# Router logits as a 385th value column, values before keys, and 128-column score weights

**Profile.** The page is one execution under the profiler, slowest core; times in us unless marked ns, Lnnn a source line. Parts: engine busy times, 40 slices in busy tenths (PEclk is TensorE's granted clock), DMA queues, the critical chain, the costliest instruction groups (busy, mean ns, idle before and its releaser), DMA issues. The chain is left out here.

```text
span 2030.4 us, 51154 instructions
## 1 busy us (share of the span) xinstructions
PE 1843.6 (91%) x22162; PEld 1135.5 (56%) x22162; DVE 1227.7 (60%) x2535; ACT 772.6 (38%) x1242; POOL 409.1 (20%) x473
## 2 busy tenths in 40 slices
PE   5999999999558988988988983999999999999999
PEld 2566666666435666666666652555555555555554
DVE  5777777777575666665666545555555555554554
ACT  3455454554234444444444323223222222222221
POOL 3565665656410100100100000000000000000000
PEclk9999999999769999999999986999999999999999
DMA  3112212121120111111111005011111111111100
GB/s 102 55 44 70 71 46 73 49 66 39 50 102 17 40 56 33 54 42 33 63 33 33 32 17 176 32 47 48 47 47 46 46 46 48 66 65 54 47 16 32
DMA packets 88954, 105.77 MB, mean 52 GB/s; under 512 B 25651, under 2 KB 88246, under 8 KB 88758
## 3 DMA queue, kind: packets, MB, share of 16 engines
q1 hardware_dynamic: 88758, 102.87, 15.8%
HBM read 65.11 MB, written 37.75 MB: 51 GB/s over the span
## 5 line engine op out<-in xcount | busy, mean ns | idle before, releaser
L885 ACT ACTIVATE mlp_act<-mlp_u_ps,mlp_u_bias,mlp_u_scale 128x512 f32<-128x512 f32 x192 | 149.2, 777 | 519.0 <-PE mlp_u_ps L1074 519.0
L963 DVE TENSOR_SCALAR mlp_act_high<-mlp_act,mlp_act_scale 128x512 f16<-128x512 f32 x192 | 93.4, 486 | 357.5 <-ACT mlp_act L885 271.2
L1091 PE MATMUL mlp_y_ps<-mlp_w_high,mlp_act_high 128*128 128x384 f16 x768 | 250.4, 326 | 1.3 <-DVE mlp_w_low L955 1.3
L1093 PE MATMUL mlp_y_ps<-mlp_w_high,mlp_act_low 128*128 128x384 f16 x768 | 250.4, 326 | 0.0
L1092 PE MATMUL mlp_y_ps<-mlp_w_low,mlp_act_high 128*128 128x384 f16 x768 | 250.4, 326 | 0.0
L1073 PE MATMUL mlp_u_ps<-mlp_zT_low,mlp_w_high 128*128 128x512 f16 x576 | 219.3, 381 | 0.0
L1072 PE MATMUL mlp_u_ps<-mlp_zT_high,mlp_w_high 128*128 128x512 f16 x576 | 219.3, 381 | 0.0
L1074 PE MATMUL mlp_u_ps<-mlp_zT_high,mlp_w_low 128*128 128x512 f16 x576 | 219.2, 380 | 0.0
L965 DVE SCALAR_TENSOR_TENSOR mlp_act_low<-mlp_act,mlp_act_scale,mlp_act_high 128x512 f16<-128x512 f32 x192 | 144.3, 751 | 6.8
L840 POOL TENSOR_SCALAR mlp_minus_mean<-mlp_mean_var 128x4 f32<-128x4 f32 x16 | 3.7, 234 | 660.9 <-DVE mlp_mean_var L928 660.9
L278 POOL TENSOR_TENSOR gnn_scores<-gnn_scores,gnn_row_max 128x768 f32<-128x768 f32 x64 | 94.3, 1474 | 167.7 <-DVE gnn_row_max L477 167.7
(11 more groups left out here) (347 smaller groups left out, 5050.7 us busy)
## 6 DMA issues: line engine op xcount, KB each, us to landing
gnn_x_in<-in_x_dram SPq DMA_DIRECT2D x16, 768.0 KB, 4.6
x_dram<-gnn_x_out SPq DMA_DIRECT2D x16, 768.0 KB, 4.5
mix_x_in<-x_dram SPq DMA_DIRECT2D x16, 768.0 KB, 6.0
h_dram<-mix_h_out SPq DMA_DIRECT2D x16, 768.0 KB, 4.3
mlp_h_in<-h_dram SPq DMA_DIRECT2D x16, 768.0 KB, 4.5
mlp_x_in<-x_dram SPq DMA_DIRECT2D x16, 768.0 KB, 7.0
out_dram<-mlp_out SPq DMA_DIRECT2D x16, 768.0 KB, 8.2
mlp_w_staging<-in_L_ffn_W_dram SPq DMA_DIRECT2D x6, 768.0 KB, 8.5
```

The source lines that it names most:

```text
L885: s_.activation(act32[:, c % 2, :], u_ps[c % BANKS][:], ACT.Gelu, bias=ubias[:, c:c + 1], scale=us[:, 0:1]).then_inc(gelu_done, 1)
L1091: mm(y, ah[:, c % RING, tk], w2h[:, c, :], start=c == 0, stop=False)
L1093: last = mm(y, al[:, c % RING, tk], w2h[:, c, :], start=False, stop=c == FC - 1)
```

**Timings so far.**

| | before |
|---|---|
| time, median of 3 | 2028.18 us |
| profiled execution | 2032.23 us, span 2030.4 us |
| TensorE (PE) busy | 1843.6 us, 91% |
| VectorE (DVE) busy | 1227.7 us, 60% |
| ScalarE (ACT) busy | 772.6 us, 38% |
| mean granted TensorE clock | 0.966 |

**Computes.**

```python
normed = _ln(hidden_states, g1, b1)
scores = jax.nn.sigmoid(jnp.einsum('bld,d->bl', normed, Wr) + br)      # router
_, idx = jax.lax.top_k(-scores, k)                                     # the 10 lowest of 64
q = (normed @ Wq + bq).reshape(b, l, H, dh)                            # used for picked rows only
kk = (normed @ Wk + bk).reshape(b, l, H, dh)
v = (normed @ Wv + bv).reshape(b, l, H, dh)
logits = jnp.einsum('blhd,bmhd->bhlm', q, kk) / jnp.sqrt(jnp.float32(dh))
probs = jax.nn.softmax(logits, axis=-1)
ctx = jnp.einsum('bhlm,bmhd->blhd', probs, v).reshape(b, l, d)
attn_out = ctx @ Wo + bo
pooled = jnp.einsum('bl,bld->bd', scores / (jnp.sum(scores, axis=1, keepdims=True) + 1e-06), normed)
mix_out = (normed + scores[..., None] * pooled[:, None, :]) @ Wm + bm
h = hidden_states + jnp.where(attn_mask[..., None], attn_out, mix_out)
```

**Change tried.** The values of a step (four products) are now projected ahead of its keys (three). The router's weights become column 385 of the value weights, so the logits of a tile come out beside its values, and the 36 single-column matmuls of `log_of` go. VectorE reads the logits from the value bank, one tile at a time. The score product takes 128 columns of the queries as its stationary operand, in place of 120. The orders of all three engines are rearranged: `spread` runs after `turn_p`, the logits and the sigmoid after the values, `lists` before the last `kv_low`, the normalisation of the next step earlier on ScalarE and VectorE.

```diff
-        GSTEP = KC * ROWQ + KC * PICK
+        GSTEP = KC * P + KC * PICK
+        wvh, wvl = a.sb("wv_high", [P, KC, D + 1], F16), a.sb("wv_low", [P, KC, D + 1], F16)
-        ORDER = (K, V, Q, M, O)
+        ORDER = (V, K, Q, M, O)
...
# ScalarE, body
                 if proj:
                     nT_out(nx, 2)
-                    score_exp(nx)
                     kv_high(nx, 0)
+                if norm:
+                    for t in range(TILES):
+                        first_norm(ah, t)
+                if proj:
                     kv_high(nx, 1)
                 if norm:
                     for t in range(TILES):
-                        first_norm(ah, t)
+                        z_high(ah, t)
...
                 if proj:
                     kv_high(nx, 3)
+                if proj:
+                    score_exp(nx)
...
# VectorE, kv_low of a value tile
+                    if n == 0:
+                        reach(dve, sexp_done, s)
+                    v.tensor_scalar(lgb[:, n:n + 1], ps[:, D:D + 1], wrs[:, 1:2], lgc0[:, 0:1], ALU.mult, ALU.add)\
+                        .then_inc(lgb_done, 1)
+                    v.tensor_tensor(vl[:, s % 2, n, :], ps[:, 0:D], vh[:, s % 2, n, :], ALU.subtract)\
...
# VectorE, body, new order from finish on
+                if tail:
+                    finish(prev, 2)
                 if norm:
                     stats(ah)
+                    finish(prev, 3)
+                if proj:
                     kv_low(nx, 0)
                     kv_low(nx, 1)
                 if norm:
                     z_low(ah, 0)
                     z_low(ah, 1)
+                if main:
+                    score_max(s)
+                if proj:
+                    kv_low(nx, 2)
                 if norm:
                     z_low(ah, 2)
+                    z_low(ah, 3)
+                if main:
+                    score_norm(s)
+                if proj:
+                    kv_low(nx, 3)
+                    logits(nx)
+                    sigmoid(nx)
+                    kv_low(nx, 4)
+                if main:
+                    pT_low(s)
+                if proj:
+                    compare(nx)
                     kv_low(nx, 5)
                 if main:
                     ctx_low(s)
                 if proj:
+                    lists(nx)
                     kv_low(nx, 6)
                 if main:
                     rows_low(s)
-                if proj:
-                    lists(nx)
...
# TensorE
-            def log_of(s):
-
-                pe.wait_ge(nTe_done, KC * (s + 1))
-                reach(pe, rank_done, s)
-                for t in range(TILES):
-                    c = slice(P * t, P * t + P)
-                    for k in range(KC):
-                        last = three(T[:, LOG + t:LOG + t + 1], nT[:, s % NB, k, 0, c], nT[:, s % NB, k, 1, c],
-                                     wrh[:, k:k + 1], wrl[:, k:k + 1], k == 0, k == KC - 1)
-                last.then_inc(log_done, 1)
...
-                        last = three(ps[:, 0:D], nT[:, s % NB, k, 0, c], nT[:, s % NB, k, 1, c], wh[:, V, k, :],
-                                     wl[:, V, k, :], k == 0, k == KC - 1)
+                        last = three(ps[:, 0:D + 1], nT[:, s % NB, k, 0, c], nT[:, s % NB, k, 1, c], wvh[:, k, :],
+                                     wvl[:, k, :], k == 0, k == KC - 1)
...
-                        st = lambda t: t[:, GSTEP * g + ROWQ * k:GSTEP * g + ROWQ * k + ROWQ]
-                        last = three(X[0:ROWQ, c], st(qh), st(ql), kh[:, s % 2, k, c], kl[:, s % 2, k, c],
+                        st = lambda t: t[:, GSTEP * g + P * k:GSTEP * g + P * k + P]
+                        last = three(X[:, c], st(qh), st(ql), kh[:, s % 2, k, c], kl[:, s % 2, k, c],
                                      k == 0, k == KC - 1)
...
# TensorE, body
                 if tail:
-                    mix(prev, 2)
-                    scatter(prev, 2)
-                if proj:
-                    log_of(nx)
+                    for t in (2, 3):
+                        mix(prev, t)
+                        scatter(prev, t)
+                if proj:
                     kv(nx, 0)
-                if tail:
-                    mix(prev, 3)
-                    scatter(prev, 3)
-                if proj:
                     kv(nx, 1)
                 if main:
                     scores(s)
                 if proj:
-                    spread(nx)
                     kv(nx, 2)
                     kv(nx, 3)
...
                 if main:
                     turn_p(s)
                 if proj:
+                    spread(nx)
                     kv(nx, 5)
                 if main:
                     attend(s)
```

More of the change, by code:

```diff
@@ L1198, in mix_phase @@
         wrf = a.sb("wr_folded", [P, KC], F32)
-        wrh, wrl = a.sb("wr_high", [P, KC], F16), a.sb("wr_low", [P, KC], F16)
         lgc0 = a.sb("logit_const", [P, 1], F32)
@@ L1242, in mix_phase @@
         MX = [a.ps(f"mix_ps{n}", [P, TOK]) for n in range(2)]
-        SUM, LOG = TILES * NODES, TILES * NODES + TILES
+        SUM = TILES * NODES
         R3 = T[:, 0:SUM].rearrange("p (t j) -> p t j", t=TILES)
@@ L1278, in mix_phase @@
         nT_done, nTe_done = sem("nT_done"), sem("nTe_done")
-        log_done, lgb_done, lgc_done, sexp_done, diag_done, sg_done = (
-            sem(n) for n in ("log_done", "lgb_done", "lgc_done", "sexp_done", "diag_done", "sg_done"))
+        lgb_done, lgc_done, sexp_done, diag_done, sg_done = (
+            sem(n) for n in ("lgb_done", "lgc_done", "sexp_done", "diag_done", "sg_done"))
         r_done, cmp_chain, rank_chain, rank_done = (
@@ L1293, in mix_phase @@
         NKV = KC + TILES
-        ORDER = (K, V, Q, M, O)
+        ORDER = (V, K, Q, M, O)
+        split = lambda n: (wvh[:, :, 0:D], wvl[:, :, 0:D]) if n == V else (wh[:, n], wl[:, n])
         flags = lambda s: (s >= 1, 0 <= s < STEPS, s + 1 < STEPS, s + 2 < STEPS)
@@ L1390, in score_exp @@
             def score_exp(s):
-                act.wait_ge(lgb_done, s + 1)
+                act.wait_ge(lgb_done, TILES * (s + 1))
                 s_.activation(ex[:], lgb[:], ACT.Exp, scale=-1.0).then_inc(sexp_done, 1)
@@ L1396, in kv_high @@
                 ps = ring[n % 2]
-                if n < KC:
+                if n >= TILES:
+                    c = n - TILES
+                    if c == 0:
+                        reach(act, s_done, s - 1)
+                    s_.activation(kh[:, s % 2, c, :], ps[:], ACT.Identity, bias=kbias[:, c:c + 1]).then_inc(kvh_done, 1)
+                else:
                     if n == 0:
[L1399 to L1402, removed]
                         reach(act, pv_done, s - 1)
-                    s_.copy(vh[:, s % 2, n - KC, :], ps[:, 0:D]).then_inc(kvh_done, 1)
+                    s_.copy(vh[:, s % 2, n, :], ps[:, 0:D]).then_inc(kvh_done, 1)
             def picked_high(s):
@@ L1456, in body @@
                     nT_out(nx, 2)
-                    score_exp(nx)
                     kv_high(nx, 0)
-                    kv_high(nx, 1)
                 if norm:
@@ L1463, in body @@
                 if proj:
+                    kv_high(nx, 1)
+                if norm:
+                    for t in range(TILES):
+                        z_high(ah, t)
+                if proj:
                     kv_high(nx, 2)
@@ L1466, in body @@
                     exp(s)
-                if norm:
-                    z_high(ah, 0)
                 if proj:
                     kv_high(nx, 3)
+                if proj:
+                    score_exp(nx)
                 if main:
                     scatter_out(s)
-                if norm:
-                    z_high(ah, 1)
                 if proj:
@@ L1478, in body @@
                     pT_high(s)
-                if norm:
-                    z_high(ah, 2)
                 if proj:
                     kv_high(nx, 5)
-                if norm:
-                    z_high(ah, 3)
                 if main:
@@ L1500, in _ @@
                 for k in range(KC):
-                    s_.activation(wh[:, n, k, :], wst[:, n, k, :], ACT.Copy, scale=gs[:, n, k:k + 1]).then_inc(wh_done, 1)
+                    s_.activation(split(n)[0][:, k, :], wst[:, n, k, :], ACT.Copy, scale=gs[:, n, k:k + 1]).then_inc(wh_done, 1)
             act.wait_ge(zeroed, 10)
@@ L1529, in logits @@
             def logits(s):
[L1531 to L1535, removed]
+                dve.wait_ge(lgb_done, TILES * (s + 1))
                 v.tensor_scalar(lgc[:], lgb[:], LOGIT_TOP, LOGIT_LOW, ALU.min, ALU.max).then_inc(lgc_done, 1)
@@ L1551, in kv_low @@
                 ps = ring[n % 2]
-                if n < KC:
-                    v.scalar_tensor_tensor(out=kl[:, s % 2, n, :], in0=ps[:], scalar=kbias[:, n:n + 1],
-                                           in1=kh[:, s % 2, n, :], op0=ALU.add, op1=ALU.subtract).then_inc(kvl_done, 1)
-                else:
```

(53 more changed lines are left out.)

**Outcome.** Run time went down by 2.2%.

The changed kernel takes 1983.27 us (median of 4 runs, 1980.7 to 1983.71) against 2028.28 us before (median of 4, with one run more than the three of the table above): a ratio of 0.9776, with a 95% interval of 0.9759 to 0.9793, or 45 us less.

A forecast was written before the change was run, and what follows sets the result against it. The prediction took TensorE, in its fixed order, to bound the middle phase: at most some 110 us removed, about 40 us given back as new waits, 70 us net. It forecast 1960 us, range 1925 to 1992 us.

The forecast's parts named there:

- TensorE bounds the middle phase: Middle phase: TensorE, in fixed order, runs almost back to back through 16 steps, so matmul time and waits removed both count.
- The prediction's own exception: Middle phase: matmul time and waits taken out count unless a later wait takes them back.
- the logits and the scores are 15 us and 31 us of matmul time: TensorE over 16 steps: dropping the logit matmuls saves 0.92 us a step, 128-column scores an estimated 1.9 us a step.
- most of the wait for the lists goes: Gathering of the picked rows: most of its 34.4 us wait goes, as lists now stand before the last low half.
- the wait of the value products for low halves: Value products on TensorE: their 22.4 us wait for low halves can go or move with another order.
- The sum of some 110 us: TensorE, middle phase: the most that removed logit and score matmuls and removed waits add up to.
- about 40 us are given back: New TensorE waits at the turn of the probabilities and at spread, together about 40 us, estimated from the order.
- the late softmax: VectorE: two more z_low ahead of the softmax, with less TensorE work between, make about 1 us wait at the probabilities' turn.
- Spread's wait: Spread on TensorE: it needs the sigmoid, which comes only after the softmax on VectorE; another 1.5 us.
- the net of 70 us: Whole kernel: what remains of at most some 110 us removed after about 40 us given back.
- the two named places: Turn of the probabilities, about 1 us of new wait, and spread, another 1.5 us; together about 40 us.
- The 385-column operand at half speed: Value products: odd row length at half speed adds 92 us over 576 matmuls, about 2050 us; chance of slower 0.04.

**Why the prediction held, and where its sum was off.**

The main cause of the measured 45 us: TensorE no longer waits for the router's lists (34.4 us before, 1.8 us after), and 44 us of matmul time (29 us of scores, 15 us of logits) and 8.1 us of waiting ahead of the logits are gone; the new order gives about 41 us of these 85 back as new waits (21.7 us more on low halves, 6.6 us more at the turn of the probabilities, their transpose, and 13.0 us at spread, the product that hands the router's scores round for the ranking). A full step of the middle phase fell from 37.46 to 34.94 us. This is a balance of the profile, not a sum of separate gains. Moving the lists alone into the old kernel brought 38 us (ratio 0.9813). Putting the 120-column scores back into the changed kernel left its step at 34.94 us. Putting the normalisation of the changed kernel back to its old places alone brought another 52 us (1931.2 us).

That TensorE bounds the middle phase, so that its matmul time and its waits both count: right for the kernel before, where moving the lists cut a step by 2.21 us for a wait of 2.07 us, and the short scores cut it by their full 1.84 us in steps without a fall of the clock. For the changed kernel it is wrong: 1.8 us more of score matmuls a step left the step as long as it was. The prediction's own exception, a later wait that takes the gain back, holds there. That the profile shows 51.6 us less busy time in a span 51.5 us shorter does not decide it, because the waits had been exchanged for others of the same sum.

That the logits and the scores are 15 us and 31 us of matmul time: right as prices. The 385th column costs nothing to speak of (327 ns against 326 ns for one matmul), and a score matmul takes 29 ns of TensorE's time with 128 columns of weights, against 54.7 ns with 120; its weight load lasts 98 ns in the trace in place of 135 ns. The Trainium skill, "TensorE: Matmul & The Clock Gate", section "Weight-path perf modes", says that a faster weight load is taken when the number of weights is 128 and the type is not fp32, and gives it as about twice as fast. The trace agrees that 128 columns load faster than 120, but by 1.4 times in the load's own duration; it is the spacing of the matmuls that gains 1.9 times. A price is not a gain, though. With the 120-column scores put back alone, the changed kernel took 1987.51 us, a ratio to before (0.9784) within the interval of the change's own (0.9776): the 29 us that the scores save are all but lost in a wait that stands behind them. And in the kernel before, the short scores alone brought about 18 us.

That most of the wait for the lists goes: right (34.4 us before, 1.8 us after). With nothing but the lists moved in the old kernel it fell to 2.0 us and no other wait of TensorE in the middle phase grew by more than 0.1 us.

That the wait of the value products for low halves, 22.4 us, can go or move: this is the step that failed. (VectorE makes the low half of a projected tile from its PSUM bank and the high half that ScalarE has taken; only then may TensorE project the next tile but one.) The sum of some 110 us counts it as won in full, and no term stood for what might replace it. It doubled: waits on low halves end 43.9 us of TensorE's idle time after, 22.4 us before. The cause is an order that the prediction did not follow on ScalarE: first_norm, the four activations that normalise a later step, stands ahead of the second value tile and waits until 909.29 us of the step read for GpSimd, so the high half of that tile is taken 5.23 us behind the first one's. With the normalisation back in its old places, it is 1.47 us and these waits are 5.8 us in all.

That about 40 us are given back, at the turn of the probabilities and at spread: right in place, too large in size, and partly for another reason. The two waits grew by 6.6 and 13.0 us, 20 us in place of 40. The prediction put the late softmax down to two z_low ahead of it. In the step read they take 1.14 us, while VectorE stood idle for 4.45 us before them, waiting for the second value tile; two more z_low stand inside the softmax. That is read from one timeline; no run took the z_low alone away. Spread's wait has the cause that was named, the sigmoid behind the softmax, as far as the timeline shows: it stays, 15.3 us, when the normalisation is put back.

So the net of 70 us came out as 45 us: 20 us too much was counted as given back at the two named places, and 44 us too little at the products that wait for low halves (22 us counted as won, 22 us added). The difference, 24 us, is about what the forecast time of 1960 us was short by (23 us). That the two errors had opposite signs is luck: had the 40 us been given back as foreseen, the time would have come out near 2003 us (an estimate, 1983 + 20), outside the range.

The 385-column operand at half speed, the way to a slower kernel: it did not happen, as the 327 ns show.

**What to carry to other kernels.**

When work is moved in engines with a fixed order, follow each moved block on its own engine up to the next thing that the busiest engine needs: what it waits for, then delays everything behind it. A block with a far deadline, such as the normalisation of a later step, belongs behind the eviction that frees a projection bank, not ahead of it; here that was worth 52 us. Saved matmul time counts only where TensorE isn't about to wait; putting one saving back in the finished kernel tells whether it counted, and the length of a full step tells it without the noise of the whole run (34.94 us with and without the short scores).

**What the runs showed of the hardware.**

Shorter matmul work cost clock here. With nothing changed but the scores, the waits stayed the same and 29 us of matmul time went, yet the kernel got only about 18 us faster. The granted clock fell to the lower level (1.2 of 2.4 GHz) for some 3.6 us about eleven times between 680 and 1180 us, where it had done so once. A step without a fall took 35.6 us, one with a fall 36.8 to 37.2 us. The fall that was read came right behind a wait of 2.07 us and a run of small matmuls; the kernel before has the same wait and seldom falls, and why is not shown. In the changed kernel, with four short waits a step, the clock shows no such fall in the same part: the stretches of 20 us from 640 to 1140 us all have 1.00.
